# Attention 0: three PSUM banks for the maxima, four for the scores, one exponential for two heads

**Trace summary.** One profiled execution on the slowest core, in us unless ns is written; L12 is line 12 of the kernel. 1 busy time (PEld: TensorE's weight loads), 2 busy tenths in 40 slices (PEclk: granted clock), 3 DMA queues, 4 the chain that ended last, 5 costly groups with the idle time before them and its releaser, 6 DMA issues. The chain is left out here.

```text
span 1489.8 us, 21698 instructions
## 1 busy us (share of the span) xinstructions
PE 1392.0 (93%) x7200; PEld 1018.4 (68%) x7200; DVE 1087.9 (73%) x2551; ACT 944.0 (63%) x1637; POOL 428.4 (29%) x538
## 2 busy tenths in 40 slices
PE   6899998799999999999989999899997899989997
PEld 4677886555656555555558887677775688877776
DVE  6665687888877877878327668877787577867765
ACT  5675884356777777767768888755553455455554
POOL 6200001542252351431100001954553100024554
PEclk9899999799999999999999999999998899999999
DMA  5410110000000000000023111122321100022232
GB/s 157 146 43 33 40 58 1 1 0 2 1 1 1 1 1 1 1 1 1 1 86 144 43 44 43 62 88 108 114 103 48 42 15 15 8 87 100 100 114 85
DMA packets 24239, 72.28 MB, mean 49 GB/s; under 512 B 2624, under 2 KB 13120, under 8 KB 19584
## 3 DMA queue, kind: packets, MB, share of 16 engines
q1 hardware_dynamic: 23408, 70.86, 13.9%
q10 hardware_dynamic: 720, 0.04, 0.0%
HBM read 67.35 MB, written 3.54 MB: 48 GB/s over the span
## 5 line engine op out<-in xcount | busy, mean ns | idle before, releaser
L1460 DVE TENSOR_REDUCE mx<-ps 128x1 f32<-128x384 f32 (+2 forms) x384 | 218.2, 601 | 49.2 <-PE ps L1327 48.3
L1327 PE MATMUL ps<-kT_m,qT_m 128*128 128x512 f32 (+3 forms) x640 | 240.5, 407 | 11.4 <-DVE mx L1457 4.0
L818 ACT ACTIVATE h<-ps,b1T 128x512 f32<-128x512 f32 x256 | 166.9, 682 | 81.8 <-PE ps L506 62.7
L1434 ACT ACTIVATE prob<-ps 128x512 f32<-128x512 f32 (+1 forms) x320 | 161.3, 592 | 75.7 <-PE ps L1347 74.7
L829 DVE TENSOR_TENSOR h_lo<-h,h_hi 128x1024 fp32r<-128x1024 f32 x128 | 162.6, 1272 | 59.6 <-ACT h_hi L823 59.6
L1327 PEld LDWEIGHTS ps<-kT_m,qT_m 128*128 128x128 f32 x640 | 120.7, 193 | 97.2 <-DVE mx L1460 40.7
L1457 DVE CUSTOM_DVE_ANT_0 ps<-ps,maskw 128x512 f32<-128x512 f32 (+3 forms) x256 | 155.9, 624 | 32.6 <-PE ps L1327 32.2
L1434 ACT ACTIVATE probx<-ps 128x512 f32<-128x512 f32 (+2 forms) x320 | 138.5, 502 | 53.9 <-PE ps L1347 51.5
L1013 DVE TENSOR_TENSOR hs_lo<-hs,hs_hi 128x512 fp32r<-128x512 f32 x136 | 110.7, 814 | 73.5 <-ACT hs_hi L982 71.7
L982 ACT ACTIVATE hs_hi<-hs 128x512 fp32r<-128x512 f32 x136 | 86.0, 632 | 121.8 <-DVE hs L1040 121.8
L935 POOL TENSOR_TENSOR sgw<-sg,cwb1a 128x512 f32<-128x512 f32 x64 | 84.9, 1328 | 233.1 <-ACT sg L999 222.1
(11 more groups left out here) (237 smaller groups left out, 3060.9 us busy)
## 6 DMA issues: line engine op xcount, KB each, us to landing
cwb<-cwd SPq DMA_DIRECT2D x32, 512.0 KB, 3.7
cwb1a<-cwd SPq DMA_DIRECT2D x16, 1024.0 KB, 4.7
cwb1b<-cwd SPq DMA_DIRECT2D x16, 1024.0 KB, 4.6
wraw<-in_W SPq DMA_DIRECT2D x16, 256.0 KB, 3.4
m1raw<-in_m SPq DMA_DIRECT2D x1, 3264.0 KB, 13.1
w0d<-W SPq DMA_DIRECT2D x1, 2048.0 KB, 9.8
W<-w0d SPq DMA_DIRECT2D x1, 2048.0 KB, 9.6
tabq<-in_rope SPq DMA_DIRECT2D x8, 256.0 KB, 3.0
```

The costliest lines, as they stand in the source:

```text
L818: nc.scalar.activation(h[:, c, :], ps[:, c, :], ACT.Gelu, bias=b1T[:, e * CH + c:e * CH + c + 1]).then_inc(h_done, 1)
L1327: nc.tensor.matmul(o, qT_m[:, g % 2, hd, t * P:(t + 1) * P], kT_m[:, k0:k1], start=True, stop=True).then_inc(mx_ps, 1)
L1434: nc.scalar.activation(slots(quad, u, hd, hd + 1)[:, 0, jd * P:], ps[:, a0_s_bank(quad, i), jd * P:], ACT.Exp, scale=SCALE0).then_inc(exp0 ...
L1460: nc.vector.tensor_reduce(out=mx0[:, g % 2, t, hd, c:c + 1], in_=ps[:, bank, 0:w], axis=AX.X, op=ALU.max).then_inc(mx_done, 1)
```

**Old kernel.**

| | us |
|---|---|
| median of 3 runs | 1495.69 (1492.8 to 1497.98) |
| the profiled execution | 1491.53, its span 1489.8 |
| TensorE busy | 1392.0 (93%) |
| VectorE busy | 1087.9 (73%) |
| ScalarE busy | 944.0 (63%) |
| GpSimd busy | 428.4 (29%) |
| exponentials, line 1434, first to last start | 284.1 to 760.5 |

**Task.**

```python
x = x + 0.5 * _L0_ffn_ref(_layernorm(x), ...)
x = x + _L0_attn_ref(_layernorm(x), ...)
x = x + 0.5 * _L0_ffn_ref(_layernorm(x), ...)
x = x + 0.5 * _L1_ffn_ref(_layernorm(x), ...)
x = x + _L1_attn_ref(_layernorm(x), ...)
x = x + 0.5 * _L1_ffn_ref(_layernorm(x), ...)
...
# _L0_attn_ref, after q, k, v:
scores = jnp.einsum('bhqd,bhkd->bhqk', q, k) * scale
scores = jnp.where(causal[None, None], scores, -jnp.inf)
att = jax.nn.softmax(scores, axis=-1)
y = jnp.einsum('bhqk,bhkd->bhqd', att, v)
y = y.transpose(0, 2, 1, 3).reshape(b, t, c)
return y @ Wc
```

**Patch.** The steps of the maximum side now always take one of banks 0 to 2 in turn. The scores take banks 3 to 6 in turn, in all quads, and the rule for the end of the last quad is gone. ScalarE runs one exponential over two neighbouring banks, for heads 0 and 1 and for heads 2 and 3, which counts as two. A score matmul waits for the exponential of the score four before it, where it waited for that of three before (five near the end).

```diff
@@ -1226,16 +1226,13 @@
             steps.append((0.5, 0, "MW"))
             steps = sorted(steps, key=lambda s: s[0])
 
-            placed, held, turn, narrow = [], {}, 0, False
+            placed, held, turn = [], {}, 0
             for step in steps:
                 if step[2] in ("TQ", "TK", "MX", "TB", "TO", "YT", "WC", "P1", "P2", "P4"):
-                    bank = 2 + turn % 2 if narrow else turn % 4
+                    bank = turn % 3
                     placed.append((step, bank, held.get(bank)))
                     held[bank] = step
                     turn += 1
-                elif step[1:6] == (QUADS - 1, "S", GROUPS - 1, 0, 2):
-                    placed.append((step, None, (held[0], held[1])))
-                    narrow = True
                 else:
                     placed.append((step, None, None))
             return placed
@@ -1247,7 +1244,7 @@
         def a0_walk(eng, act_on, first, last):
             for (at, quad, kind, *args), bank, before_it in a0_order:
                 if first <= at < last:
-                    act_on(eng, quad, kind, args, bank, before_it and (before_it if kind == "S" else (before_it[1], *before_it[2:])))
+                    act_on(eng, quad, kind, args, bank, before_it and (before_it[1], *before_it[2:]))
 
         MX_CREDIT = 1000
         MXS, SS = 160, 160
@@ -1298,19 +1295,12 @@
                                         start=kt == 0, stop=kt == 4 * g + 3)
             last.then_inc(pv_ps, 1)
 
-        S_BANKS = (4, 5, 6, 0, 1)
-        LAST_S = 96
-
-        def a0_s_bank(quad, i):
-
-            return 4 + i % 3 if quad < QUADS - 1 or i < LAST_S else S_BANKS[(i - LAST_S) % 5]
+        def a0_s_bank(i):
+
+            return 3 + i % 4
 
         def a0_pe_step(pe, quad, kind, args, bank, before_it):
-            if kind != "S":
-                a0_wait_bank(pe, before_it)
-            elif before_it:
-                for _, of_quad, *user in before_it:
-                    a0_wait_bank(pe, (of_quad, *user))
+            a0_wait_bank(pe, before_it)
             if kind in ("TQ", "TK"):
                 g, = args
                 pe.wait_ge(stack_done, 8 * quad + 2 * g + 2)
@@ -1342,9 +1332,8 @@
                     pe.wait_ge(kts_done, 4 * quad + g + 1)
                 i = 4 * u + hd
                 keys, queries = kT_s[:, kt * P:(kt + 1) * P], qT_b[g % 2][hd]
-                apart = 4 if quad == QUADS - 1 and i >= LAST_S + 3 else 2
-                pe.wait_ge(exp0_done, SS * quad + (i - apart if i > 2 else 0) + CREDIT)
-                nc.tensor.matmul(ps[:, a0_s_bank(quad, i), jd * P:], keys, queries[:, jd * P:], start=True, stop=True).then_inc(s0_ps, 1)
+                pe.wait_ge(exp0_done, SS * quad + (i - 3 if i > 3 else 0) + CREDIT)
+                nc.tensor.matmul(ps[:, a0_s_bank(i), jd * P:], keys, queries[:, jd * P:], start=True, stop=True).then_inc(s0_ps, 1)
                 if hd == 3 and kt % 2 and kt > 1:
                     a0_pe_values(pe, quad, g, kt - 3)
                     a0_pe_values(pe, quad, g, kt - 2)
@@ -1429,9 +1418,11 @@
                 wait(act, pv_ps, 40 * quad + u - 3 + RING)
                 if "F0a" in layers and quad == 0 and u == 2 and hd == 0:
                     act.wait_ge(w0_saved, 16)
-                i = 4 * u + hd
-                act.wait_ge(s0_ps, SS * quad + i + 1)
-                nc.scalar.activation(slots(quad, u, hd, hd + 1)[:, 0, jd * P:], ps[:, a0_s_bank(quad, i), jd * P:], ACT.Exp, scale=SCALE0).then_inc(exp0_done, 1)
+                if hd % 2:
+                    i = 4 * u + hd - 1
+                    bank = a0_s_bank(i)
+                    act.wait_ge(s0_ps, SS * quad + i + 2)
+                    nc.scalar.activation(slots(quad, u, hd - 1, hd + 1)[:, :, jd * P:], ps[:, bank:bank + 2, jd * P:], ACT.Exp, scale=SCALE0).then_inc(exp0_done, 2)
                 if kt == 1 and g and hd == 3:
                     a0_act_values(act, quad, g - 1)
             elif kind == "PVL":
```

**Outcome.** Slower: a run takes 2.7% more time than it did.

| | before | after |
|---|---|---|
| median, us | 1496.84 (1492.8 to 1499.72) | 1533.67 (1530.27 to 1542.6) |
| ratio | | 1.027 (95% interval 1.0227 to 1.0314) |
| first to last value product in the trace, us | 461.7 | 497.0 |
| VectorE busy, us | 1087.9 | 1093.9 |
| ScalarE busy, us | 944.0 | 928.2 |

What follows compares the result with a forecast made beforehand. The prediction took TensorE to set the pace in attention 0, through how soon banks come free. Full cycles +14 us and the last stretch +4 made +18, lowered to +13 for disappearing exponential waits: 1509 us, range 1488 to 1532.

Steps and rivals of the forecast that it cites:

- TensorE sets the pace, and what counts is how soon banks come free after a value product: Attention 0: TensorE takes 5.62 us a cycle; what counts is banks coming free in the 3.7 us after a value product.
- The next value product starts 0.2 us later: Full cycles of attention 0: eighth maximum waits until about 3.35 us, delaying the value product; +14 us over some 70 cycles.
- The present waits for an exponential partly disappear with the fourth score bank, −5 us: Attention 0: score waits for exponentials, 0.20 us before a cycle's last score, partly disappear, lowering +18 us to +13.
- A pair costs about 1.0 us, ScalarE gains almost nothing, and the pair starts late: ScalarE in attention 0: pair about 1.0 us against 0.50 per single exponential; starts only with its second score, 0.46 us later.
- In the last stretch +4 us: End of attention 0, no maxima left: five score banks become four in pairs, 0.45 us more a cycle, eight cycles.
- The rival: the fourth bank removes the wait for exponentials in every cycle, 1480 us: Attention 0: that wait holds TensorE every cycle; removing it gives −16 us over 80 cycles at 0.2; faster had chance 0.2.

**Why the direction was right and the size wrong.**

The main cause is the fourth bank taken from the maxima. With that one line changed and nothing else, the kernel took 1525.1 us against 1489.2, a ratio of 1.0236 (1.0194 to 1.0278); the whole change has 1.0270 (1.0227 to 1.0314). In the traces it is 25.7 of the 35.3 us by which the stretch from the first to the last value product grew. The bank costs mainly through the reductions that free it: with each maximum taken over half of its columns, so that a reduction is shorter, the same line cost 9.7 us. Below, a cycle goes from one value product to the next.

- *TensorE sets the pace, and what counts is how soon banks come free after a value product.* This held. VectorE has as much work as before, but its idle time for want of a maximum matmul rose by 26.4 us (80.5 to 106.9), and by 22.8 (to 103.3) with the bank alone taken away. TensorE gives it nothing during the 1.9 us of a value product; with three banks filled instead of four VectorE runs dry earlier, and afterwards TensorE waits for it.
- *The next value product starts 0.2 us later.* This is the term that was mis-sized; it measured 0.46 us. The forecast put the eighth maximum of a cycle at about 3.35 us after the restart (the first maximum behind the value product), held by the fifth reduction, and in a cycle of the third quad it came at 3.24. But at the forecast's even 0.23 us a matmul TensorE would reach it at about 3.2 us only, with little to lose. In the kernel before it was issued at 2.80 us, since nine of the sixteen matmuls are 384 wide and the waits lie at the end of the cycle. The loss on that matmul is 0.44 us, and the cycle went from 5.62 to 6.03 us. With three banks for the maxima and nothing else changed it came at 3.23 us, just as late, but the wait of 0.20 us for an exponential behind it was gone, and the cycle took 5.87 us; with the pairs such a wait was back (0.21 us). Over the 60 cycles up to the fourth quad (300.00 to 665.96 us before, 311.69 to 705.02 after) the whole change came to 27.4 us, 0.46 a cycle, of which the three banks alone make 22.7; the forecast had +14 for some 70 cycles.
- *The present waits for an exponential partly disappear with the fourth score bank, −5 us.* This step failed as well. With four score banks and single exponentials the scores' waits for exponentials did fall, from 23.7 to 14.8 us over the stretch, but the pairs raised them to 35.2. Nor did the shorter waits give time: beside three banks for the maxima, four score banks left the stretch at 488.1 us against 487.4 (1.6 us gained, then 2.3 lost over the last eight value products, where the kernel before had five). With reductions over half of the columns the same banks were worth 4.9 us (456.3 to 451.4), in spite of 2.2 lost at the end, so it was the wait for maxima that covered the gain.
- *A pair costs about 1.0 us, ScalarE gains almost nothing, and the pair starts late.* This held. Four pairs took 3.87 us and eight single exponentials 4.03; ScalarE's busy time fell by 15.8 us, and yet the pairing made the stretch 8.9 us longer. The pairs themselves took about 1.02 us. The Trainium skill, in "ScalarE: Activation LUTs", section "What ACT_TABLE_LOAD costs", gives 186 ns + 0.833 ns a column for one instruction with immediate scale and bias, which makes an estimated 1039 ns at 1024 columns. By that figure the trace agrees (1.02 us).
- *In the last stretch +4 us.* Its total held, in part by luck: the last eight value products there span 35.01 us after and 30.78 before, +4.2. The forecast had eight cycles at 0.45 us; it was mostly four cycles, each 0.8 to 1.2 us longer. Some 2.3 us of it come from having four score banks in place of five: single exponentials over four banks span 33.04 us, and ScalarE's idle time a cycle is 0.99 us there where it was 0.5. The pairs, which start only with their second score, add the other 2.0.
- *The rival: the fourth bank removes the wait for exponentials in every cycle, 1480 us.* No run bears it out at these reductions. With halved reductions, three banks for the maxima and single exponentials, the fourth score bank did shorten the cycle, from 5.62 to 5.30 us.

The two limits do not add up. With the full reductions the lost bank costs 25.7 us and the pairing on top of it 8.9; with halved reductions the lost bank costs 9.7 and the pairing 23.6. While TensorE waits for a maximum, the pair that a score would have waited for gets done: in the one cycle the pairs added 0.17 us with full reductions (5.86 to 6.03) and 0.48 with halved ones (5.30 to 5.78). That is why halving the reductions left a gap of 28.4 us between the two kernels: it took away one wait and brought the other into view. So the share of the bank holds for this order, the bank first and the pairs on top of it. The pairing with four banks for the maxima was not tried, and what it alone would cost stays open: four, four and the bank of the value products make nine, and there are eight. The 9.7 us that the lost bank costs with halved reductions were not taken apart either; the waits of maximum matmuls for ScalarE's copies of transposes rose there from 3.6 to 10.5 us.

The Trainium skill, in "Perfetto Trace Analysis", section "Matmuls", says that independent matmuls should rotate through different PSUM banks so that their evacuation overlaps the next ones. The trace agrees: VectorE's idle time ahead of a reduction was 0.88 us through a value product with four banks and 1.56 us with three.

**What to carry to other kernels.**

A ring of banks in front of a slower engine should hold what that engine does while the producer is busy elsewhere: here 1.9 us of value product, against reductions of 0.56 to 0.69 us each, was where the fourth bank paid. Before moving a bank, take from the timeline when the producer now reaches each matmul, not its average pace; the slack before the wait is what the change eats. Joining two instructions saves little on an engine that already overlaps them (here 0.04 us a pair), and it delays the first half and frees both buffers at once. And when two rings share one in-order engine, lifting one wait may only show the other: each is to be measured with the other lifted.

**What was not expected.**

The fixed part of an instruction on ScalarE hardly counts in a queue: eight exponentials of 512 columns took 4.03 us, four of 1024 took 3.87, so each join saved 0.04 us. The granted clock of TensorE ahead of attention 0 differed between executions of programs that do the same work up to there: a mean of 0.97 and of 0.94 over the first 260 us, both between the levels of 1.2 and 2.4 GHz. With the lost bank alone the first transposes of attention 0 came at 257.3 us, with the whole change, at the lower clock, at 266.0: 8.7 us, nearly a quarter of what the change costs, ahead of anything that it touches. Two whole executions should not be compared without that stretch set apart.
